# V of an attention unit ahead of the output's transposes, 18 norms' tiles on ScalarE, and five smaller moves

## The chip, the cores and the metric

One Trainium2 chip, eight cores. Each core runs the same program on its own part of the input (a batch and a stride of the sequence), without talking to the others. The metric is the device time of the slowest core in microseconds (us). Each core has TensorE (PE, matrix products and transposes), VectorE (DVE), ScalarE (ACT), GpSimd (POOL) and the queue of SyncE (SP) that issues the transfers. Each engine takes its instructions in program order; engines wait for each other by semaphores only, written by hand.

## The reference

The input is x, 2 x 2048 x 128. With LN a layer norm without weights:

```python
x = x + 0.5 * ffn0(LN(x))            # 8 experts, all on every token: silu(x Wg) * (x Wu) @ Wd
x = x + attention0(LN(x))            # 16 heads of 8, within each of 4 strides of the sequence
x = x + 0.5 * ffn0(LN(x))            # the same 8 experts again
x = x + 0.5 * moe1(LN(x))            # 16 experts of 64, top 2 of them, gate and up clamped
x = x + attention1(LN(x))            # weighted norms inside, in front and behind; 8 heads of 64, one k and v
x = x + 0.5 * moe1(LN(x))
```

Float32 products are made as three float16 products of high and low parts ("split"): a tensor T is held as TH and TL = T - TH.

## The kernel before

The core's 2048 tokens are four groups g of 512, each four tiles of 128 tokens (TG = 4). X holds the residual. PSUM has eight banks; C_BANK serves all transposes and projections in turn: `claim_c` makes each user wait until the one before it has been evacuated, in program order.

**Layer 0** is one loop over steps n. Steps 0 to 255 are the two FFN passes (8 blocks b of 32 steps, a block for a group): each step makes a gate product (three 128x512 matmuls at L315 to L317) in its first half and an up product in its second, then the down product of the step four before. SG (silu or tanh of the gate, ScalarE L637/L640, DVE L709), H = SG x up (DVE L721/L725), HH = high part (ScalarE L649), HL = H - HH (POOL L677) lead from one to the other. **Attention of layer 0** is woven into the same loop from step 67 on, as 16 units of 8 steps (a = n - 67): scores, their row maxima (MX, DVE L1754), exponentials (P, ScalarE L1681), products with V. The table A0 gives the step t of a unit in which each part comes: k and q, otr (the transposes of the output OS, L1626), v (V's product, then its evacuation by DVE, L1803), mt (the maxima's transposes, L1644). `att0_first_*` is called in a step's first half, behind gate and scores; `att0_second_*` in its second, behind up and down. Every fourth unit ends a group: turn (AOH, AOL L1783), project, bias, stats, apply and tr at the steps of C0.

**A norm** is: statistics (DVE, `norm_stats`), rstd (POOL, `norm_rstd`: L240, L264, L267), the four normalized tiles XN (DVE, `norm_apply`, L278), their transposes (PE, L290), XTH (ScalarE) and XTL (DVE L309). CF gives the steps of these parts behind the end of an FFN block, early_norm those of groups 1 to 3 at the start. p numbers the norm passes by what they feed: 0 the first FFN pass, 1 attention 0, 2 the second FFN pass, 3 the MoE, 4 attention 1, 5 the last MoE. In the trace the tiles are XNf for p = 0, 1 and 3, XNa for 2, XNm for 4 and 5.

**The MoE** works in rounds r of two halves, eight pairs of experts to a group: gate and up products, UC (ScalarE L1036/L1041, DVE L1106), SGM (ScalarE L1052), GB (DVE L1115), MH (DVE L1124), MHH (ScalarE L1030), MHL (POOL L1080, the last pair's by DVE L1097), down product. `CM` gives the rounds of a group's closing: evac (YTM, L1047), turn, add, stats, apply, tr, hi, lo, k, v. In a round POOL's `moe_pool` makes MHL in the first half and rstd in the second. FIRST is the span of groups 0 to 3, SECOND the one group of the last pass; `LAST_PAIR` is its last pair. Behind it come YTM, four transposes, the add to X and one DMA to `out`.

**Attention 1** has eight heads of 16 steps; a string for each head says how its probabilities are split: "a" PH by ScalarE and PL by POOL, "v" both by DVE (L1488, L1493), "f" not split, by float32 matmuls (L1363).

## Time and profile before

| | |
|---|---|
| median of 3 runs | 1084.87 us (1083.92 to 1084.96) |
| profiled execution | 1083.33 us |
| its span, slowest core (core 0) | 1081.3 us |
| spans of all cores | 1077.4 to 1081.3 us |
| PE busy | 972.1 us, 90% |
| DVE, ScalarE, POOL busy | 803.6, 680.9, 638.5 us (74%, 63%, 59%) |
| DMA | 12.00 MB, nearly all at the start |

The span runs from the first to the last instruction; 2.0 us of the execution lie around it. A row of the timeline gives an instruction's start and duration, and in brackets how long its engine had been idle and who ended that; durations of PE's rows overlap, so the distance of starts is the time that a matmul takes. Lines (L315) are those of the kernel before.

### The profile page before, as it was taken

What the parts mean: (1) busy time and instruction counts of PE and PEld (TensorE: products, weight loads), DVE (VectorE), ACT (ScalarE), POOL (GpSimd) and SP (SyncE); (2) the same over time, 40 slices, a digit from 0 to 9 for tenths busy, and PEclk for the clock granted to TensorE, in tenths of its full rate; (3) what the DMA queues carried; (4) which work ended last, traced back from release to release, by engine and by line L of the source; (5) the groups of instructions that cost most, each with busy time, mean ns of one, the idle gap of its engine ahead of it and who ended that gap; (6) DMA issues with size and microseconds to landing.
All of it is one profiled execution on the core that took longest, in us unless ns stands there. A gap on an engine that the chain in (4) does not pass through costs nothing. (4 is left out here: it accounts for less than half of the span.)

```text
span 1081.3 us, 18033 instructions; the slowest of 8 cores (1077.4 to 1081.3 us)
## 1 busy us (share of the span) xinstructions
PE 972.1 (90%) x6266; PEld 436.4 (40%) x6266; DVE 803.6 (74%) x1427; ACT 680.9 (63%) x1154; POOL 638.5 (59%) x655
## 2 busy tenths in 40 slices
PE   5899898999998998899889999999978779999986
PEld 2344333333333333333333344444434336656672
DVE  5888767877787789788887474665558888888666
ACT  5565446666656675666566755665656448787935
POOL 3887876545544555455643356664745338787833
PEclk9999999999999999999999999999999899999999
DMA  8410000000000000000000000000000000000000
GB/s 229 135 11 1 1 1 1 1 1 2 1 1 2 1 1 2 1 1 2 1 1 1 1 2 1 1 2 1 1 0 1 6 4 4 4 6 4 2 1 11
DMA packets 16714, 12.00 MB, mean 11 GB/s; under 512 B 4304, under 2 KB 13936, under 8 KB 16624
## 3 DMA queue, kind: packets, MB, share of 16 engines
q1 hardware_dynamic: 16624, 10.85, 3.9%
q8 instruction: 50, 0.82, 0.3%
q14 instruction: 40, 0.33, 0.1%
HBM read 10.06 MB, written 0.26 MB: 10 GB/s over the span
## 5 line engine op out<-in xcount | busy, mean ns | idle before, releaser
L677 POOL TENSOR_TENSOR HL<-H,HH 128x512 f16<-128x512 f32 x256 | 296.5, 1165 | 264.5 <-ACT HH L649 262.0
L649 ACT CAST HH<-H 128x512 f16<-128x512 f32 x256 | 158.0, 617 | 19.4 <-DVE H L721 19.2
L640 ACT ACTIVATE SG<-PS 128x512 f32<-128x512 f32 x127 | 75.9, 597 | 139.6 <-PE PS L317 139.2
L1754 DVE TENSOR_REDUCE MX<-PS 128x2 f32<-128x1024 f32 x128 | 156.2, 1220 | 9.8 <-PE PS L1593 9.8
L721 DVE SCALAR_TENSOR_TENSOR H<-SG,PS 128x512 f32<-128x512 f32 x129 | 87.8, 682 | 87.2 <-PE PS L317 45.0
L709 DVE SCALAR_TENSOR_TENSOR SG<-SG,PS 128x512 f32<-128x512 f32 x127 | 87.0, 685 | 79.9 <-ACT SG L640 79.0
L637 ACT ACTIVATE SG<-PS 128x512 f32<-128x512 f32 x129 | 76.8, 595 | 104.1 <-PE PS L317 103.8
L1469 POOL TENSOR_TENSOR PL<-P,PH 128x512 f16<-128x512 f32 x100 | 118.0, 1198 | 33.2 <-ACT PH L1440 30.1
L1681 ACT ACTIVATE P<-PS 128x1024 f32<-128x1024 f32 x128 | 130.5, 1020 | 0.5
L315 PE MATMUL PS<-XTH,WU 128*128 128x512 f16 x256 | 99.1, 387 | 8.3 <-DVE H L721 4.5
L315 PE MATMUL PS<-XTH,WG 128*128 128x512 f16 x256 | 98.3, 384 | 4.2 <-DVE SG L709 2.1
L315 PE MATMUL PS<-HH,WD 128*128 128x512 f16 x256 | 97.6, 381 | 3.0 <-POOL HL L677 2.4
L316 PE MATMUL PS<-XTL,WG 128*128 128x512 f16 x256 | 98.2, 384 | 0.0
L317 PE MATMUL PS<-XTH,WG 128*128 128x512 f16 x256 | 98.2, 383 | 0.0
L317 PE MATMUL PS<-XTH,WU 128*128 128x512 f16 x256 | 97.8, 382 | 0.0
L316 PE MATMUL PS<-XTL,WU 128*128 128x512 f16 x256 | 97.7, 382 | 0.0
L316 PE MATMUL PS<-HL,WD 128*128 128x512 f16 x256 | 97.5, 381 | 0.0
L317 PE MATMUL PS<-HH,WD 128*128 128x512 f16 x256 | 97.5, 381 | 0.0
L1271 DVE TENSOR_REDUCE MX<-PS 128x1 f32<-128x512 f32 x128 | 83.7, 684 | 16.8 <-PE PS L1263 16.3
L725 DVE TENSOR_TENSOR H<-SG,PS 128x512 f32<-128x512 f32 x127 | 86.2, 679 | 6.7 <-PE PS L317 5.7
L1436 ACT ACTIVATE P<-PS 128x512 f32<-128x512 f32 x119 | 72.0, 609 | 29.6 <-PE PS L1348 29.6
L1080 POOL TENSOR_TENSOR MHL<-MH,MHH 128x512 f16<-128x512 f32 x39 | 48.9, 1257 | 43.0 <-ACT MHH L1030 29.0
(276 smaller groups left out, 2071.7 us busy)
## 6 DMA issues: line engine op xcount, KB each, us to landing
WST<-in_L_ffn_Wg SPq DMA_DIRECT2D x8, 256.0 KB, 5.5
WST<-in_L_ffn_Wu SPq DMA_DIRECT2D x8, 256.0 KB, 5.4
WST<-in_L_ffn_Wd SPq DMA_DIRECT2D x8, 256.0 KB, 7.1
X<-in_L_attn_x SPq DMA_DIRECT2D x4, 256.0 KB, 7.9
RMD<-in_L_ffn_down_proj SPq DMA_DIRECT2D x1, 512.0 KB, 9.5
QB<-Q SPq DMA_DIRECT2D x8, 64.0 KB, 1.9
RWQ<-in_L_attn_Wq SPq DMA_DIRECT2D x1, 256.0 KB, 4.5
RWO<-in_L_attn_Wo SPq DMA_DIRECT2D x1, 256.0 KB, 6.9
```

Of the source, the lines that this page charges most:

```text
L315: nc.tensor.matmul(out, w[0], x[0], start=start, stop=False, **kw)
L316: nc.tensor.matmul(out, w[0], x[1], start=False, stop=False, **kw)
L317: return nc.tensor.matmul(out, w[1], x[0], start=False, stop=stop, **kw)
L649: nc.scalar.copy(HH[:, m % 4, :], H32[:, m % 4, :]).then_inc(s["hi"], 1)
L677: nc.gpsimd.tensor_tensor(HL[:, m % 4, :], H32[:, m % 4, :], HH[:, m % 4, :], ALU.subtract).then_inc(s["h"], 1)
L709: nc.vector.scalar_tensor_tensor(out=SG[:, n % 2, :], in0=SG[:, n % 2, :], scalar=1.0, in1=PS[:, ffn_bank(n, 0), :], op0=ALU.add, op1=ALU. ...
L721: nc.vector.scalar_tensor_tensor(out=H32[:, n % 4, :], in0=SG[:, n % 2, :], scalar=2.0, in1=PS[:, ffn_bank(n, 1), :], op0=ALU.mult, op1=AL ...
L725: nc.vector.tensor_tensor(H32[:, n % 4, :], SG[:, n % 2, :], PS[:, ffn_bank(n, 1), :], ALU.mult).then_inc(s["prod"], 1)
L1271: nc.vector.reduce_max(MX1[:, u % 4, i * NG + kc:i * NG + kc + 1], PS[:, M_BANK + t % 2, :], AX.X)\
L1469: nc.gpsimd.tensor_tensor(PL[:, st % RP, :], P1[:, st % 4, :], PH[:, st % RP, :], ALU.subtract).then_inc(s["plp"], 1)
L1681: nc.scalar.activation(P32[:, slot:slot + 2, :], PS[:, S0_BANK:S0_BANK + 2, :], ACT.Exp, scale=float(D0) ** -0.5).then_inc(s["p32"], 1)
L1754: nc.vector.reduce_max(MX[:, mu % 2, first:first + TG + 1:TG], PS[:, M0_BANK:M0_BANK + 2, :], AX.X)\
```

## The change

It has seven parts.

1. In a unit of attention 0, V's product moves from t=3, second half, to t=2, first half, and the output's transposes from t=2, first half, to t=2, second half. The code of `att0_first_pe`/`att0_second_pe` and of the two DVE functions changes places to match.
2. The normalized tiles of all norms for which `by_act` holds are made by ScalarE: (x - m) * rstd as rstd * x + (-m * rstd), with `scale` and `bias` read from tiles. POOL makes -m and -m * rstd behind rstd: two instructions more for each norm, the second behind a wait for the first two (the count of rstd's semaphore is now three a norm). In layer 0 the tiles stand on ScalarE one step after DVE's, ahead of that step's SG; in the MoE ahead of the closing's XTH, MHH and UC of the same round.
3. CF's tr goes from 15 to 14.
4. In the MoE, rstd moves on POOL from the second half of round r to the first half of round r+1, behind MHL.
5. MHL of the last pass's pair 5 (of 0 to 7), too, is made by DVE instead of POOL.
6. At the end YTM, the transposes (now over two banks), the add and the DMA are made in two halves of 256 columns.
7. In head 0 of attention 1 step 3 is "f" instead of "v".

DVE gets two waits in `norm_stats` (for the tiles and the factors of the norm before), and one before the last norm. The diff, cut:

```diff
@@ -124,6 +124,8 @@
                 self.rs = sb(f"RS{tag}", [P, TG])
+                self.nm = sb(f"NM{tag}", [P, TG])
+                self.mr = sb(f"MRS{tag}", [P, TG])
                 self.xn = sb(f"XN{tag}", [P, TG, C])
@@ -246,6 +248,9 @@
             r = nf(p, g)
+            if r:
+                v.wait_ge(chain(p).sem["xn"], r * TG)
+                v.wait_ge(chain(p).sem["rstd"], 3 * r)
             for i in range(TG):
@@ -266,11 +271,35 @@
                 .then_inc(chain(p).sem["rstd"], 1)
+            nc.gpsimd.tensor_scalar(chain(p).nm[:, :], chain(p).mv[:, :, 0], -1.0, None, ALU.mult)\
+                .then_inc(chain(p).sem["rstd"], 1)
+            pool.wait_ge(chain(p).sem["rstd"], 3 * r + 2)
+            nc.gpsimd.tensor_tensor(chain(p).mr[:, :], chain(p).nm[:, :], chain(p).rs[:, :], ALU.mult)\
+                .then_inc(chain(p).sem["rstd"], 1)
+
+        def by_act(p, g):
+
+            return p < 5 and (p, g) not in ((0, 0), (4, NG - 1))
+
+        def norm_apply_act(a, p, g):
+
+            if not by_act(p, g):
+                return
+            r = nf(p, g)
+            a.wait_ge(chain(p).sem["rstd"], 3 * r + 3)
+            if r:
+                a.wait_ge(chain(p).sem["xp"], r)
+            for i in range(TG):
+                nc.scalar.activation(chain(p).xn[:, i, :], X[:, g * TG + i, :], ACT.Identity,
+                                     bias=chain(p).mr[:, i:i + 1], scale=chain(p).rs[:, i:i + 1])\
+                    .then_inc(chain(p).sem["xn"], 1)

         def norm_apply(v, p, g):

+            if by_act(p, g):
+                return
             r = nf(p, g)
-            v.wait_ge(chain(p).sem["rstd"], r + 1)
+            v.wait_ge(chain(p).sem["rstd"], 3 * r + 1)
             if nf(p, g):
@@ -442,7 +471,7 @@
         MLEAD0, VLAG0, PRING = 12, 5, 6
-        A0 = dict(k=1, q=1, otr=2, v=3, m_nm=3, mt=4)
+        A0 = dict(k=1, q=1, otr=2, v=2, m_nm=3, mt=4)
         C0 = dict(turn=3, project=4, bias=5, stats=5, apply=7, tr=11)
@@ -452,7 +481,7 @@
         ATT_AT = 67
-        CF = dict(evac=4, turn=6, add=6, stats=7, apply=9, tr=15)
+        CF = dict(evac=4, turn=6, add=6, stats=7, apply=9, tr=14)
         CF_AFTER = dict(CF, tr=11)
@@ -629,6 +658,15 @@
                     norm_hi(a, 0, g, C_BANK)
+                g = early_norm(n - 1, "apply")
+                if g is not None:
+                    norm_apply_act(a, 0, g)
+                b = ffn_closing(n - 1, "apply")
+                if b is not None:
+                    norm_apply_act(a, *ffn_next(b))
+                g = att0_closing(n - 1 - ATT_AT, "apply")
+                if g is not None:
+                    norm_apply_act(a, 2, g)
                 if n < FFN_N:
@@ -893,7 +931,8 @@
         FIRST, SECOND = (0, NG), (NG, NG + 1)
-        LAST_PAIR = (NG + 1) * PAIRS - 1
+        HALVES = (slice(0, GT // 2), slice(GT // 2, GT))
+        LOW_BY_DVE = ((NG + 1) * PAIRS - 3, (NG + 1) * PAIRS - 1)
         CM = dict(evac=5, turn=6, add=6, stats=6, apply=7, tr=8, hi=8, lo=8, k=9, v=10)
@@ -989,9 +1028,10 @@
                                          start=part is BD[0], stop=False)
-                pe.wait_ge(s["h"], m + (m != LAST_PAIR))
-                if m == LAST_PAIR:
-                    pe.wait_ge(s["hlast"], 1)
+                if m in LOW_BY_DVE:
+                    pe.wait_ge(s["hlast"], LOW_BY_DVE.index(m) + 1)
+                else:
+                    pe.wait_ge(s["h"], m + 1 - (m > LOW_BY_DVE[0]))
                 split3(PS[:, MY_BANK, :], (MD[0][:, k, :], MD[1][:, k, :]), (MHH[:, m % 4, :], MHL[:, m % 4, :]),
@@ -1000,7 +1040,15 @@
             gi = moe_closing(r, span, "turn")
-            if gi is not None:
+            if gi is not None and span == SECOND:
+                claim_c(pe, s["x"], gi + 1)
+                for i in range(TG):
+                    if i % 2 == 0:
+                        pe.wait_ge(s["yt"], NG + 1 + i // 2)
+                    turn = nc.tensor.transpose(PS[:, (C_BANK, MG_BANK)[i // 2], i * P:(i + 1) * P], YTM[:, i * P:(i + 1) * P], ID32[:, :])
+                    if i % 2:
+                        turn.then_inc(s["ft"], 1)
+            elif gi is not None:
                 claim_c(pe, s["x"], gi + 1)
@@ -1044,7 +1092,8 @@
                 a.wait_ge(s["down"], PAIRS * (gi + 1))
-                nc.scalar.mul(YTM[:, :], PS[:, MY_BANK, :], 0.5 / ALPHA).then_inc(s["yt"], 1)
+                for part in HALVES if span == SECOND else (slice(0, GT),):
+                    nc.scalar.mul(YTM[:, part], PS[:, MY_BANK, part], 0.5 / ALPHA).then_inc(s["yt"], 1)
             if moe_live(r, span):
@@ -1057,6 +1106,9 @@
                 route_keep(a, s, gi, 0)
+            gi = moe_closing(r, span, "apply")
+            if gi is not None:
+                norm_apply_act(a, 4, gi)
             gi = moe_closing(r, span, "hi")
@@ -1073,25 +1125,25 @@
             m = r - HI_LAG[late_span(span)]
-            if half == 0 and moe_live(m, span) and m != LAST_PAIR:
+            if half == 0 and moe_live(m, span) and m not in LOW_BY_DVE:
...
+                gi = moe_closing(r - 1, span, "stats")
+                if gi is not None:
+                    norm_rstd(pool, 4, gi)
...
-            gi = moe_closing(r, span, "stats")
-            if gi is not None:
-                norm_rstd(pool, 4, gi)

         def moe_dve(v, s, r, half, span, kv):
             m = r - HI_LAG[late_span(span)]
-            if half == 0 and moe_live(m, span) and m == LAST_PAIR:
+            if half == 0 and moe_live(m, span) and m in LOW_BY_DVE:
                 v.wait_ge(s["hi"], m + 1)
@@ -1131,7 +1183,12 @@
             gi = moe_closing(r, span, "add")
-            if gi is not None:
+            if gi is not None and span == SECOND:
+                x = X[:, 0:TG, :].rearrange("p t c -> p (t c)")
+                for i, part in enumerate(HALVES):
+                    v.wait_ge(s["ft"], NG + 1 + i)
+                    nc.vector.tensor_tensor(x[:, part], x[:, part], PS[:, (C_BANK, MG_BANK)[i], part], ALU.add).then_inc(s["x"], 1)
+            elif gi is not None:
                 add_x(v, s, gi, C_BANK)
@@ -1212,6 +1269,8 @@
                 return "avaavafavafavaav"[st]
+            if u == 0:
+                return {3: "f", 8: "f", 13: "v"}.get(st, "a")
             return {3: "v", 13: "v", 8: "f"}.get(st, "a")
@@ -1526,6 +1585,7 @@
             v.wait_ge(s["wo"], ROUNDS)
+            v.wait_ge(chain(4).sem["rstd"], 3 * NG)
             carry_v()
@@ -1618,13 +1678,13 @@
                        xt(1, u // HEADGROUPS)).then_inc(s["kp"], 1)
-            u, t = unit_at(a, -UT)
-            if u is not None and t == A0["otr"]:
-                pe.wait_ge(s["oev"], u + 1)
-                claim_c(pe, s["post"], u + 1)
+            if u is not None and t == A0["v"]:
+                hg = u % HEADGROUPS
+                claim_c(pe, s["vf"], u + 1)
                 for i in range(TG):
-                    last = nc.tensor.transpose(PS[:, C_BANK, i * P:(i + 1) * P], OS[:, i * P:(i + 1) * P], ID32[:, :])
-                last.then_inc(s["otr"], 1)
+                    last = split3(PS[:, C_BANK, i * 32:(i + 1) * 32], xt_tile(1, u // HEADGROUPS, i),
+                                  [w[:, hg * 32:(hg + 1) * 32] for w in WV0])
+                last.then_inc(s["vp"], 1)
             g = att0_closing(a, "turn")
@@ -1652,13 +1712,13 @@
                        xt(1, u // HEADGROUPS)).then_inc(s["qp"], 1)
-            if u is not None and t == A0["v"]:
-                hg = u % HEADGROUPS
-                claim_c(pe, s["vf"], u + 1)
+            u, t = unit_at(a, -UT)
+            if u is not None and t == A0["otr"]:
+                pe.wait_ge(s["oev"], u + 1)
+                claim_c(pe, s["post"], u + 1)
                 for i in range(TG):
-                    last = split3(PS[:, C_BANK, i * 32:(i + 1) * 32], xt_tile(1, u // HEADGROUPS, i),
-                                  [w[:, hg * 32:(hg + 1) * 32] for w in WV0])
-                last.then_inc(s["vp"], 1)
+                    last = nc.tensor.transpose(PS[:, C_BANK, i * P:(i + 1) * P], OS[:, i * P:(i + 1) * P], ID32[:, :])
+                last.then_inc(s["otr"], 1)
             g = att0_closing(a, "project")
@@ -1764,6 +1824,33 @@

+            u, t = unit_at(a, 2 * UT)
+            if u is not None and t == A0["v"]:
+                v.wait_ge(s["vp"], u + 1)
+                if u >= 4:
+                    v.wait_ge(s["av"], (u - 3) * TG)
+                hg = u % HEADGROUPS
+                bias = BV0[:, hg * 32:(hg + 1) * 32].rearrange("p (o j d) -> p o j d", o=1, d=D0)
+                nc.vector.tensor_tensor(
+                    V0[:, u % 4, :, :, 0:D0],
+                    PS[:, C_BANK, 0:TG * 32].rearrange("p (t j d) -> p t j d", t=TG, d=D0),
+                    bias.broadcast_to([P, TG, HPU, D0]), ALU.add).then_inc(s["vf"], 1)
+            g = att0_closing(a, "turn")
+            if g is not None:
+                v.wait_ge(s["aohi"], g + 1)
+                nc.vector.tensor_tensor(AOL[:, :], PS[:, C_BANK, :], AOH[:, :], ALU.subtract)\
+                    .then_inc(s["aolo"], 1)
+            g = att0_closing(a, "tr")
+            if g is not None:
+                norm_lo(v, 2, g, C_BANK)
+            u, t = unit_at(a, UT)
+            if u is not None and t == A0["mt"]:
+                v.wait_ge(s["mt"], u + 1)
+                nc.vector.tensor_tensor(QA[:, u % 4, :], QA[:, u % 4, :], PS[:, C_BANK, :], ALU.add)\
+                    .then_inc(s["mrow"], 1)
+
+        def att0_second_dve(v, s, a):
+
             u, t = unit_at(a, -UT)
@@ -1892,9 +1952,11 @@

-            sp.wait_ge(moe_s["x"], NG + 1)
-            sp.dma_start(x_dram(d["out"], 0), X[:, 0:TG, :]).then_inc(out_done, 16)
-            sp.wait_ge(out_done, 16)
+            for i in range(2):
+                tiles = slice(i * TG // 2, (i + 1) * TG // 2)
+                sp.wait_ge(moe_s["x"], NG + 1 + i)
+                sp.dma_start(x_dram(d["out"], 0)[:, tiles, :], X[:, tiles, :]).then_inc(out_done, 16)
+            sp.wait_ge(out_done, 32)

```

(Left out: the same change of a wait's count before attention 1's first norm, and the removal of the moved pieces from `att0_second_dve`.)

## Rows read from the trace of the kernel before

**Rows 1.** The page's busy table: engine, busy us, share of the span, instructions.

```profile
PE 972.1 (90%) x6266; PEld 436.4 (40%) x6266; DVE 803.6 (74%) x1427; ACT 680.9 (63%) x1154; POOL 638.5 (59%) x655
```

**Rows 2.** View of waits, PE: waiting line, releaser: us in total, times, longest.

```profile
PE PS L315 <- DVE XTL L309: 6.7, 7, 1.4
...
PE PS L315 <- DVE AOL L1783: 4.0, 3, 1.3
...
PE PS L315 <- DVE H L725: 3.7, 10, 0.5
...
PE PS L1644 <- DVE V L1803: 2.4, 7, 0.4
```

**Rows 3.** Timeline, PE, first norms: start, us, instruction, [idle before, releaser].

```profile
30.79 0.63 PE L290 MATMUL PS<-ID,XNf 128*128 128x128 f32 x4 [2.26 <-issue]
...
32.16 0.63 PE L316 MATMUL PS<-XTL,WU 128*128 128x512 f16 x1
...
35.53 0.38 PE L315 MATMUL PS<-XTH,WU 128*128 128x512 f16 x1
...
50.65 0.63 PE L290 MATMUL PS<-ID,XNf 128*128 128x128 f32 x4 [2.01 <-issue]
...
68.10 0.63 PE L290 MATMUL PS<-ID,XNf 128*128 128x128 f32 x4 [1.28 <-issue]
```

**Rows 4.** Timeline, DVE, the same stretch.

```profile
26.18 4.50 DVE L278 TENSOR_SCALAR XNf<-X,MVf,RSf 128x128 f32<-128x128 f32 x4
```

**Rows 5.** Groups by line and shape, ScalarE: busy us, mean ns, idle before.

```profile
L628 ACT ACTIVATE YT<-PS 128x512 f32<-128x512 f32 x8 | 4.8, 597 | 1.1 <-PE PS L317 1.1
...
L1071 ACT CAST V<-PS 128x256 f16<-128x256 f32 x4 | 1.5, 374 | 5.4 <-PE PS L317 5.4
```

**Rows 6.** Groups by line and shape, POOL.

```profile
L264 POOL TENSOR_SCALAR VEf<-MVf 128x4 f32<-128x4 f32 x12 | 2.3, 193 | 0.8
```

**Rows 7.** Timeline, DVE, first norm of attention.

```profile
107.60 6.43 DVE L278 TENSOR_SCALAR XNf<-X,MVf,RSf 128x128 f32<-128x128 f32 x4 [0.23 <-POOL RSf L267]
```

**Rows 8.** Timeline, POOL, the same stretch.

```profile
113.92 1.15 POOL L677 TENSOR_TENSOR HL<-H,HH 128x512 f16<-128x512 f32 x1
```

**Rows 9.** Timeline, DVE, attention units.

```profile
214.76 0.67 DVE L725 TENSOR_TENSOR H<-SG,PS 128x512 f32<-128x512 f32 x1
...
290.91 1.22 DVE L1754 TENSOR_REDUCE MX<-PS 128x2 f32<-128x1024 f32 x1
```

**Rows 10.** Timeline, PE, the same units.

```profile
216.00 0.38 PE L315 MATMUL PS<-XTH,WU 128*128 128x512 f16 x1
...
291.47 0.38 PE L317 MATMUL PS<-HH,WD 128*128 128x512 f16 x1
```

**Rows 11.** Timeline, PE, six places from 644 on.

```profile
645.61 0.39 PE L315 MATMUL PS<-XTH,WU 128*128 128x512 f16 x1 [1.12 <-DVE H L721]
...
731.17 0.39 PE L315 MATMUL PS<-XTH,MU 128*128 128x512 f16 x1 [2.41 <-DVE UC L1106]
...
808.19 1.09 PE L290 MATMUL PS<-ID,XNf 128*128 128x128 f32 x4 [2.59 <-issue]
...
823.87 0.39 PE L315 MATMUL PS<-MHH,MD 128*128 128x512 f16 x1 [1.78 <-POOL MHL L1080]
...
890.00 0.39 PE L1263 MATMUL PS<-KA,Q 128*128 128x512 f16 x1 [0.80 <-DVE MX L1271]
...
1077.19 0.63 PE L335 MATMUL PS<-ID,YTM 128*128 128x128 f32 x4 [0.78 <-ACT YTM L1047]
```

**Rows 12.** Timeline, ScalarE, last FFN norm and group 1 of the MoE.

```profile
806.50 0.72 ACT L1041 ACTIVATE UC<-UC,MOST 128x512 f32<-128x512 f32 x1
...
825.46 0.78 ACT L298 ACTIVATE XA<-PS,NB,NW 128x512 f32<-128x512 f32 x1 [0.37 <-PE PS L290]
```

**Rows 13.** Timeline, POOL, group 1 of the MoE.

```profile
822.66 1.15 POOL L1080 TENSOR_TENSOR MHL<-MH,MHH 128x512 f16<-128x512 f32 x1
```

**Rows 14.** Timeline, DVE, the end.

```profile
1074.56 0.88 DVE L1097 TENSOR_TENSOR MHL<-MH,MHH 128x512 f16<-128x512 f32 x1 [0.68 <-ACT MHH L1030]
```

More of the change, by code:

```diff
@@ L1404, in att1_pe @@
             keep_warm(22)
-            pe.wait_ge(chain(5).sem["rstd"], nf(5, 0) + 1)
+            pe.wait_ge(chain(5).sem["rstd"], 3 * nf(5, 0) + 1)
             keep_warm(16)
@@ L1765, in att0_first_dve @@
         def att0_first_dve(v, s, a):
-            u, t = unit_at(a, -UT)
-            if u is not None and t == A0["otr"]:
-                hg = u % HEADGROUPS
-                o = PS[:, C_BANK, :].rearrange("p (t j d) -> p t j d", t=TG, d=32)
-                rc = RC[:, 0:TG * HPU].rearrange("p (t j o) -> p t j o", t=TG, o=1)
-                v.wait_ge(s["otr"], u + 1)
-                nc.vector.reciprocal(rc, o[:, :, :, D0:D0 + 1]).then_inc(s["rc"], 1)
-                v.wait_ge(s["rc"], u + 1)
-                if hg == 0 and u:
-                    v.wait_ge(s["aot"], u // HEADGROUPS)
+            u, t = unit_at(a, 2 * UT)
[3 more added lines that the diff above has]
+                    v.wait_ge(s["av"], (u - 3) * TG)
+                hg = u % HEADGROUPS
+                bias = BV0[:, hg * 32:(hg + 1) * 32].rearrange("p (o j d) -> p o j d", o=1, d=D0)
                 nc.vector.tensor_tensor(
-                    AO[:, :, hg * 32:(hg + 1) * 32].rearrange("p t (j d) -> p t j d", d=D0),
-                    o[:, :, :, 0:D0], rc.broadcast_to([P, TG, HPU, D0]), ALU.mult).then_inc(s["post"], 1)
+                    V0[:, u % 4, :, :, 0:D0],
+                    PS[:, C_BANK, 0:TG * 32].rearrange("p (t j d) -> p t j d", t=TG, d=D0),
+                    bias.broadcast_to([P, TG, HPU, D0]), ALU.add).then_inc(s["vf"], 1)
             g = att0_closing(a, "turn")
@@ L1794, in att0_second_dve @@
         def att0_second_dve(v, s, a):
-            u, t = unit_at(a, 2 * UT)
-            if u is not None and t == A0["v"]:
-                v.wait_ge(s["vp"], u + 1)
-                if u >= 4:
-                    v.wait_ge(s["av"], (u - 3) * TG)
-                hg = u % HEADGROUPS
-                bias = BV0[:, hg * 32:(hg + 1) * 32].rearrange("p (o j d) -> p o j d", o=1, d=D0)
+            u, t = unit_at(a, -UT)
+            if u is not None and t == A0["otr"]:
+                hg = u % HEADGROUPS
+                o = PS[:, C_BANK, :].rearrange("p (t j d) -> p t j d", t=TG, d=32)
+                rc = RC[:, 0:TG * HPU].rearrange("p (t j o) -> p t j o", t=TG, o=1)
+                v.wait_ge(s["otr"], u + 1)
+                nc.vector.reciprocal(rc, o[:, :, :, D0:D0 + 1]).then_inc(s["rc"], 1)
+                v.wait_ge(s["rc"], u + 1)
+                if hg == 0 and u:
+                    v.wait_ge(s["aot"], u // HEADGROUPS)
                 nc.vector.tensor_tensor(
-                    V0[:, u % 4, :, :, 0:D0],
-                    PS[:, C_BANK, 0:TG * 32].rearrange("p (t j d) -> p t j d", t=TG, d=D0),
-                    bias.broadcast_to([P, TG, HPU, D0]), ALU.add).then_inc(s["vf"], 1)
+                    AO[:, :, hg * 32:(hg + 1) * 32].rearrange("p t (j d) -> p t j d", d=D0),
+                    o[:, :, :, 0:D0], rc.broadcast_to([P, TG, HPU, D0]), ALU.mult).then_inc(s["post"], 1)
             g = att0_closing(a, "project")
```

## Prediction

> **What bounds the kernel now.** Every core does the same, so one core's trace tells all. I read the page's busy table first: TensorE (PE) works 90% of the span [rows 1], no other engine over three quarters, so only PE's idle time and its slow stretches can be won. The view of waits then sorts PE's idle time by what ended it [rows 2]: the reader is to see that no single wait carries it; the two waits most frequent in step with an attention unit (H of L725, V of L1803) are short. The timeline of PE over the first norms [rows 3] gives the second price of a gap: after the 2.26 us gap at 28.5 the matmuls are listed at 0.63 instead of 0.38 us from 32.16 to 35.53, eight of them 0.43 us apart instead of 0.22. That is the clock at its lower level, 1.2 against 2.4 GHz, and costs 1.7 us; the gaps of 2.01 and 1.28 us [rows 3] brought none. So I go through the change site by site, and ask at each which wait ends last.
>
> **Normalized tiles on ScalarE.** Words say 15 norms; the code's condition moves 18 (3 early, 8 between FFN blocks, 4 in attention, 3 of the MoE). Each has 4 tiles of 128x128. On DVE the four took 4.50 us at the first early norm [rows 4], since each tile stood behind a POOL instruction. ScalarE's price isn't in the trace. A 128x512 activation with two pointers takes 0.78 [rows 12], a plain one 0.60, a 128x256 one 0.37 [rows 5]. So a pointer costs some 0.09, 256 columns 0.22, and a 128x128 tile with two pointers 0.37 - 0.11 + 0.18 = 0.44 us; overlapping by 0.1, four make an estimated 1.5 us. Bounds: 4 x 0.26 = 1.1 (pointers free) and 4 x 0.48 = 1.9 (no overlap). DVE's 4.50 us against an estimated 1.5 decides where POOL works beside DVE. The Trainium skill speaks against the move ("ScalarE: Activation LUTs", Rules for kernel authors: multiply and add belong on VectorE, not on ScalarE); by it nothing would be won at these norms and the sum would lose its 11 us of early norms and block 7; the trace disagrees here. The same page (What ACT_TABLE_LOAD costs) prices an activation at 186 ns, 0.833 ns a column and 93 ns a pointer, less 93 ns overlap: 1.64 us for four tiles, 0.1 more at each site. Each norm also gets two small POOL instructions of about 0.2 us [rows 6] with their hand-over, +0.55 us for what follows on POOL.
>
> Early norms: PE's gaps of 2.26, 2.01 and 1.28 [rows 3] wait for the transposes' input. With ScalarE's 1.5 in the place of 4.5 the first goes with its slow stretch (2.26 + 1.7, less 0.5 because HL stands 0.55 later on POOL: -3.5), the second -2.0, the third -1.3: **-6.8** (-4 if half of each stays, to -7.5).
>
> First norm of attention, about 107: here DVE's four tiles take 6.43 us [rows 7]. But POOL's HL at 113.92 [rows 8] comes behind pieces of weights of 2.1 us each, and PE needs it whatever DVE does; POOL gets 0.55 more work. Naively the wait for H (1.3 us) goes; I take **+0.5** (down to -3.7).
>
> End of block 7: PE waits 2.41 us until 731.17 [rows 11] for UC behind the four tiles; a slow stretch follows (1.7). ScalarE is free there, so both go: **-4.3** (the two and a shorter chain to the next gate; -3 to -4.5). The last norm of attention stands at 645, where PE waits 1.12 us [rows 11] for H behind the tiles; ScalarE's own wait for rstd will hold up HH instead: **-0.3** (0 to -1.1).
>
> Last FFN norm: PE waits until 808.19 [rows 11], rstd then being ready two us before, at 806.1. ScalarE is in UC until 806.50 + 0.72 = 7.22 [rows 12], then 1.5 to 808.8: **+0.65** (0 to +1).
>
> MoE, where the factor (rstd) goes behind MHL. Group 0: nothing waits. Group 1: today rstd's instructions (1.5 us), then MHL 822.66 to 823.8 [rows 13], PE idle until 823.87 after 1.78 us [rows 11]. In the other order MHL runs from 821.15, so that gap goes (-1.5), but rstd with its two followers is done at 822.3 + 1.5 + 0.55 = 824.4. ScalarE waits for it at the head of its queue, and behind it stand MHH, two UC, SGM and XA. XA is at 825.46 today [rows 12], then at about 828.5, and with the same steps behind it the k product comes 3.1 later: net **+3.3** (+1 to +4.5). PE then idles over 2 us at a time, as before slow stretches [rows 3]: **+1.5** (0 to +3). Group 2: its 3 us gap shrinks, its k product stays where XA allows: **0** (±1.5).
>
> **V ahead of O's transposes.** Both use the one C bank, claimed in order: whoever comes second waits until the first is evacuated. Today the transposes come in the first half of the step t=2, and V in t=3. Now V goes first and its evacuation (0.28 us) stands on DVE behind MX, 290.91 to 292.13 [rows 9]. PE would be through with its matmuls at 291.47 + 0.22 = 291.69 [rows 10] and waits until 292.4 and the signal: a stall of **0.9 us**, in 13 of 16 units. What it may give back: the waits for H of L725 (3.7 us, 10 times) and for V at L1644 (2.4, 7 times) [rows 2], about 0.4 each, when PE comes later anyway. But DVE's chain gate, SG, MX, MT, H hangs on PE's gate matmul: it moves by the stall and a longer AO step, 1.2 us. H, today from 214.76 for 0.67 [rows 9], ends at 216.6, and the up product comes at 216.7 instead of 216.00 [rows 10]: **+0.69** for each of six plain units, +4.1. Units with a closing differ: where the waits for AOL (1.3, 3 times [rows 2]) are part of the shift disappears in them, +0.4 x 3 = +1.2; where PE waits for XTL (1.4 at most [rows 2]) the step moves one ahead (tr 15 to 14) and off V, -0.5 x 3 = -1.5; the first two units have a wait of their own before V or YT, which goes (-1.1); DVE without 16 tiles of attention, -0.6; units without V, -0.3. Sum **+1.8** (-10 to +9).
>
> **One more split of head 0's.** PH and PL (0.43 and 1.43 us) leave DVE near 890, where PE waits 0.80 [rows 11] and 0.42 for MX; its fp32 matmuls cost 0.33: **-0.7** (-1.5 to +0.3).
>
> **End in halves, one more MHL by DVE.** Today PE is through at 1076.41, YTM, transposes at 1077.19 [rows 11], add and DMA follow. Halves overlap evacuation, turn and add: -0.6 at most, -0.45 taken; the output's DMA behind it stays. MHL on DVE takes 0.88 [rows 14], and delays the GB behind it, and with it the next products: +0.9. Sum **+0.45** (-0.5 to +1).
>
> **Sum:** -6.8 +0.5 -4.3 -0.3 +0.65 +4.8 +0 +1.8 -0.7 +0.45 = **-3.9 us**. The profiled execution took 1083.33 us (span 1081.3 and 2.0 around it), so 1079.4; the median, 1084.87, lies 1.5 above it: **1081.0 us**.
>
> **Rivals.**
> A. *V ahead works.* If V's evacuation isn't late on PE (DVE reads the bank before MX in practice, or PE comes to it later than I have it), there is no stall and 13 units give back 0.45 + 0.36: -10 instead of +1.8, **1069 us**. For it: these two waits recur in nearly every unit. Against it: MX is in front of V's evacuation in DVE's program, and ends 0.4 after PE is there.
> B. *The stall isn't refunded* (slower). PE pays 0.9 in 13 units, the H and V waits stay since DVE's chain shifts with PE: +11.7 instead of +1.8. With the other parts at -5.7 that is +6.0: **1091 us**. The change becomes slower than the noise from (5.7 + 2.2)/13 = 0.61 us for a unit on; I have 0.14 on average but 0.69 in the plain ones. For it: six units stand there already.
> C. *The tiles move and nothing is won.* ScalarE stands at the head of its queue for rstd also at the early norms and block 7, and delays HH and the gate's SG as DVE did UC. Half of the 11.1 us is lost: 1086.5; with the attention at zero **1085 us**, no change. Against it: ScalarE is the less busy engine, and its program puts the tiles one step after DVE's.
> D. *POOL is freed.* DVE's four tiles at 107 take 6.43 us where POOL is busy throughout [rows 7, 8]: one engine holds the other off. If DVE's tiles hold off POOL as well, HL near 107 comes earlier once they are gone, and -3.7 takes the place of +0.5: **1077 us**. HL at 113.92 has its usual 1.15 us right behind them [rows 8], which speaks against it. The Trainium skill says ("SBUF — State Buffer", SBUF: two separate sides) that DVE and GpSimd share a pair of ports as an exclusive lock, and that the loser waits in full; DVE's side of it agrees with these rows.
>
> **How the numbers follow.** Forecast 0.44, A 0.16, B 0.20, C 0.13, D 0.07. A measurement of this kernel tells about 0.2%, 2.2 us, from no change. Of the forecast 0.37 lies on the faster side, 0.07 within; A and D are faster; B slower; C mostly the same, 0.02 slower. Faster 0.60, same 0.18, slower 0.22. The bounds of the forecast alone (block 7, MoE, first norms) make 1076 to 1086. To leave out no more than two in ten, the range reaches most of the way to A and to B: 1071 to 1090.
>
> **What would show it.** Early norms: no PE gap over 1 us at 28, 48 and 66, and no slow matmuls at 32. Attention: PE's wait for V at the transposes L1626 or their successor, 0.9 us, about 13 times, and the waits for H down. Block 7: no gap at 731. MoE: ScalarE's first tile of group 1 some 2 us after today's MHH, k at 832 instead of 829. End: YTM in two. The prediction is wrong if the sum over attention is beyond ±5 us, or if the early norms still show DVE's gaps under ScalarE's name.

## The result, and the profile after

The changed kernel takes 1082.6 us (median of 14 runs) against 1085.7 of the kernel before on the same chips: ratio 0.9971, 95% interval 0.9963 to 0.9979, so 3.1 us faster (2.3 to 4.0). The forecast was 1081.0 us, its range 1071 to 1090. In some executions of either kernel (5 of 14 before, 3 of 14 changed) two or more cores ran at a lower granted clock and ended some 20 us or more late; the ratio leaves these executions out.

The page of the changed kernel, slowest core (core 7, span 1080.5 us), its busy table, answers to [rows 1]:

```profile
PE 973.9 (90%) x6266; PEld 437.2 (40%) x6266; DVE 755.1 (70%) x1355; ACT 707.4 (65%) x1227; POOL 646.9 (60%) x696
```

DVE has 48 us less, ScalarE 27 and POOL 8 more. PE is as busy as before. What ended its idle time stands in the view of waits of the changed kernel (line, releaser: us in total, times, longest), which answers to [rows 2]. The three products of a split are now at L344 to L346, the output's transposes at L1720, V's evacuation at L1834, HL at L715, MHL at L1132:

```profile
PE PS L1720 <- DVE V L1834: 10.4, 13, 0.8
...
PE PS L319 <- issue: 8.9, 3, 3.3
PE PS L344 <- POOL HL L715: 8.6, 7, 2.5
...
PE PS L344 <- POOL MHL L1132: 6.6, 7, 2.7
...
PE PS L344 <- DVE H L763: 0.7, 3, 0.3
```

The first row is new and the largest of all: 13 waits of 0.8 us for V's evacuation. The waits for H in attention fell from 3.7 to 0.7 us.

To place the gains, each landmark is a matmul that both kernels have (a step's gate product, a round's), its start taken on every core of the profiled execution. The table gives the median over the eight cores of each stretch's length, less that of the kernel before, us. "Order undone", "V first" and the others are the experiments below. A slow stretch is, as in the prediction, a row of matmuls 0.43 us apart instead of 0.22; each costs 0.21 us.

```
stretch (landmarks)                after  order undone  V first  MoE tiles DVE  tiles only   best
start to step 8                    -0.47      -0.05      -1.27       -0.93         -0.34    -0.06
steps 8 to 24, early norms         -3.98      -3.98      -3.98       -3.97         -3.97    -3.98
steps 40 to 48, 1st attention norm +0.58      +0.58      +0.58       +0.58         +0.58    -0.06
steps 48 to 67                     +0.04      +0.58      +0.04       +0.29         +0.23    +0.54
steps 67 to 200, attention         +1.33      +0.29     -12.67       +1.33         +0.26   -12.67
steps 200 to 208                   -0.40      -0.41      -0.41       -0.41         -0.41    -0.42
steps 232 to 238, block 7          -4.17      -4.17      -4.17       -4.17         -4.17    -4.16
MoE rounds 19 to 24                +0.71      +0.70      +0.70       +0.71         +0.71    +0.02
MoE rounds 24 to 28, group 1       +3.08      +3.81      +3.08       +0.50         +2.52    +1.45
round 28 to head 0's first q, k    +0.57      +1.54      +0.29       -0.53         +1.78    +0.91
head 0 and 8 steps                 +0.16      +0.19      +0.49       +0.41         +1.24    +0.22
last four down products, to end    +1.23      +1.44      +0.99       +1.18         +0.01    -0.63
```

Adding all stretches gives -1.3 for the changed kernel, not -3.1: the profiled execution of before was 2.4 us under its later median, that of after 0.4. Single stretches are sharper than the totals, since those without a slow stretch of the clock repeat within 0.1 us on every core. The first row is not one of them: the code up to step 40 is the same in the first three columns, and the row goes from -1.27 to -0.05.

**Early norms.** Timeline of PE, changed kernel, core 7, [rows 3]'s places (the second and the third gap are alike, 0.51 us at 44 and 61):

```profile
25.89 0.39 PE L344 MATMUL PS<-HH,WD 128*128 128x512 f16 x1 [2.55 <-POOL HL L715]
26.34 0.63 PE L346 MATMUL PS<-HH,WD 128*128 128x512 f16 x1
...
60.90 0.39 PE L344 MATMUL PS<-HH,WD 128*128 128x512 f16 x1 [0.51 <-POOL HL L715]
```

The rows before were core 0's. PE of core 7 before has at the same place

```profile
24.96 0.39 PE L315 MATMUL PS<-HH,WD 128*128 128x512 f16 x1 [1.58 <-POOL HL L677]
```

The first HL on POOL, core 7, before and then changed, behind the second of the two new instructions:

```profile
23.75 1.15 POOL L677 TENSOR_TENSOR HL<-H,HH 128x512 f16<-128x512 f32 x1
```

```profile
24.07 0.20 POOL L277 TENSOR_TENSOR MRSf<-NMf,RSf 128x4 f32<-128x4 f32 x1
24.22 1.62 POOL L715 TENSOR_TENSOR HL<-H,HH 128x512 f16<-128x512 f32 x1
```

The tiles on ScalarE:

```profile
24.30 1.65 ACT L293 ACTIVATE XNf<-X,MRSf,RSf 128x128 f32<-128x128 f32 x4 [0.86 <-POOL MRSf L277]
```

The waits for the tiles are gone (no L319 there), but PE waits for HL. At the first norm that wait isn't new: seven of the eight cores before had 1.58 us of it (core 0, the one shown in [rows 3], had not), and the change makes it 2.55 on six cores, 0.97 more. HL starts 0.47 later, behind POOL's two instructions, and its row is 0.47 longer; why it is longer isn't shown. At the second and third norm 0.51 us are new. The slow stretch stood near 48 us, behind the second norm's gap, on six cores before, near 32 on core 0 alone, and nowhere on core 3; changed, it stands behind the gap of 2.55 on four cores (7 or 8 matmuls), and on the other four it isn't there. ScalarE's four tiles took 1.65 us where DVE's took 4.50 [rows 4]. By groups (busy us, mean ns):

```profile
L293 ACT ACTIVATE XNf<-X,MRSf,RSf 128x128 f32<-128x128 f32 x44 | 18.1, 484 | 3.1 <-POOL MRSf L277 3.1
L293 ACT ACTIVATE XNa<-X,MRSa,RSa 128x128 f32<-128x128 f32 x16 | 6.6, 484 | 1.6 <-POOL MRSa L277 1.6
L293 ACT ACTIVATE XNm<-X,MRSm,RSm 128x128 f32<-128x128 f32 x12 | 4.9, 483 | 8.2 <-POOL MRSm L277 8.2
```

44, 16 and 12 tiles are 18 norms: the mean is 483 or 484 ns in all three groups, whatever POOL does beside them. The Trainium skill's price ("ScalarE: Activation LUTs", What ACT_TABLE_LOAD costs) gave an estimate of 1.64 us for four; the 1.65 measured agrees.

**Attention.** DVE and PE of the changed kernel in one unit, [rows 9, 10]'s counterparts:

```profile
204.60 1.22 DVE L1814 TENSOR_REDUCE MX<-PS 128x2 f32<-128x1024 f32 x1
205.74 0.28 DVE L1834 TENSOR_TENSOR V<-PS,BV 128x128 f32<-128x128 f32 x1
```

```profile
204.98 0.38 PE L346 MATMUL PS<-HH,WD 128*128 128x512 f16 x1
206.16 0.63 PE L1720 MATMUL PS<-ID,OS 128*128 128x128 f32 x4 [0.80 <-DVE V L1834]
```

PE is through at 205.4 and waits for an evacuation of 0.28 us that stands behind 1.22 us of MX.

**MoE, group 1.** DVE, ScalarE, then PE:

```profile
816.00 0.93 DVE L1176 SCALAR_TENSOR_TENSOR MH<-UC,GB 128x512 f32<-128x512 f32 x1
```

```profile
818.93 1.65 ACT L293 ACTIVATE XNm<-X,MRSm,RSm 128x128 f32<-128x128 f32 x4 [5.00 <-POOL MRSm L277]
820.48 0.60 ACT L1078 CAST MHH<-MH 128x512 f16<-128x512 f32 x1
...
822.90 0.77 ACT L327 ACTIVATE XA<-PS,NB,NW 128x512 f32<-128x512 f32 x1
```

```profile
820.67 0.63 PE L319 MATMUL PS<-ID,XNm 128*128 128x128 f32 x4 [3.19 <-issue]
...
826.34 0.38 PE L344 MATMUL PS<-XTH,WK 128*128 128x512 f16 x1 [0.55 <-ACT S L922]
```

ScalarE stands idle for 5.00 us at the head of its queue, waiting for POOL's factor, and MHH, UC (two), SGM and XA run behind the tiles. MHH's input MH was ready at 816.93, 3.5 us before MHH ran. The gap of 1.78 before MHL's product [rows 11] is down to 0.19.

**The end.** PE and DVE:

```profile
1069.50 0.39 PE L344 MATMUL PS<-MHH,MD 128*128 128x512 f16 x1 [0.52 <-POOL MHL L1132]
1073.71 0.39 PE L344 MATMUL PS<-MHH,MD 128*128 128x512 f16 x1 [2.74 <-POOL MHL L1132]
1076.57 1.09 PE L1048 MATMUL PS<-ID,YTM 128*128 128x128 f32 x4 [0.57 <-ACT YTM L1096]
```

```profile
1069.12 0.88 DVE L1149 TENSOR_TENSOR MHL<-MH,MHH 128x512 f16<-128x512 f32 x1 [0.68 <-ACT MHH L1078]
1069.92 0.68 DVE L1167 SCALAR_TENSOR_TENSOR GB<-SGM,PS 128x512 f32<-128x512 f32 x1
```

MHL of pair 5 costs DVE a wait of 0.68 and 0.88 us ahead of the next GB and MH.

### The profile page after: what moved, and what is told of

Read it like the earlier page. It is cut to its first block and busy times, and to the rows that moved or that the text cites. A ratio compares the mean times of both kernels' runs of the same rounds, so it can differ in the third digit from the quotient of the medians.

```text
span 1080.5 us, 18094 instructions; the slowest of 8 cores (1077.1 to 1080.5 us)
## 1 busy us (share of the span) xinstructions
PE 973.9 (90%) x6266; PEld 437.2 (40%) x6266; DVE 755.1 (70%) x1355; ACT 707.4 (65%) x1227; POOL 646.9 (60%) x696
## 5 line engine op out<-in xcount | busy, mean ns | idle before, releaser
L715 POOL TENSOR_TENSOR HL<-H,HH 128x512 f16<-128x512 f32 x256 | 299.7, 1177 | 252.0 <-ACT HH L687 245.6
L344 PE MATMUL PS<-HH,WD 128*128 128x512 f16 x256 | 97.3, 380 | 8.9 <-POOL HL L715 8.6
L344 PE MATMUL PS<-XTH,WG 128*128 128x512 f16 x256 | 97.9, 382 | 5.3 <-DVE SG L747 3.6
L344 PE MATMUL PS<-XTH,WU 128*128 128x512 f16 x256 | 98.8, 386 | 2.2 <-DVE H L759 1.4
L346 PE MATMUL PS<-XTH,WU 128*128 128x512 f16 x256 | 97.8, 382 | 0.0
L346 PE MATMUL PS<-XTH,WG 128*128 128x512 f16 x256 | 97.8, 382 | 0.0
L346 PE MATMUL PS<-HH,WD 128*128 128x512 f16 x256 | 97.3, 380 | 0.0
L1132 POOL TENSOR_TENSOR MHL<-MH,MHH 128x512 f16<-128x512 f32 x38 | 47.2, 1242 | 49.1 <-ACT MHH L1078 35.5
```

What stands on the lines that cost most here:

```text
L344: nc.tensor.matmul(out, w[0], x[0], start=start, stop=False, **kw)
L346: return nc.tensor.matmul(out, w[1], x[0], start=False, stop=stop, **kw)
L715: nc.gpsimd.tensor_tensor(HL[:, m % 4, :], H32[:, m % 4, :], HH[:, m % 4, :], ALU.subtract).then_inc(s["h"], 1)
```

## The experiments

**1. The order of V and O's transposes undone.** `A0` with v=3, the code of the four functions as before, `tr=15`; all else as changed.

> The changed kernel, with V back at t=3 behind O's transposes, the block norm's tr back at 15, all other parts kept. Theory (the stall of 0.8 us in 13 units is mostly refunded by the waits for H and V that go, as in the trace of the changed kernel, where attention as a whole lost 1.7 to 2.0 us): about 1.8 us faster than the changed kernel, 1080.8 us; PE's 13 waits for V ahead of the transposes go, the waits for H (0.45) and V (0.36) come back. Rival (the stall isn't refunded): 9 us faster, 1073 us. Rival (V ahead gains in sum, the loss in attention has another cause): slower than the changed kernel by 2 us or more.

Measured: 1082.9 us, ratio 0.9974 (0.9963 to 0.9985), no difference to the changed kernel; the 1.8 us of the theory don't show in the time. In the table attention is 1.0 us shorter than with the change; the 13 waits for V are gone and H's are back:

```profile
PE PS L344 <- DVE H L763: 3.7, 10, 0.4
```

The idle time of PE in attention is 2.0 us shorter (the gaps of a core add up to 32.9 us, or 33.2 on one, against 34.9), as the theory has it. But all eight cores have a slow stretch of 5 or 6 matmuls near 410 us, where the changed kernel has none in attention, and it takes half of that back.

The MoE from round 24 to head 0 is 1.7 us longer. The gap ahead of group 1's transposes is the same 3.19 us; seven cores have a gap of 0.9 us ahead of it that the changed kernel hasn't, and a longer slow stretch of the clock behind it, whose first and last full rows on core 5 are

```profile
822.25 0.63 PE L344 MATMUL PS<-XTH,MG 128*128 128x512 f16 x1
...
825.24 0.63 PE L345 MATMUL PS<-MHL,MD 128*128 128x512 f16 x1
```

It is 8 or 9 matmuls long on seven cores, where the changed kernel has 5 to 8. So the order itself, as it stands, costs 1.0 us where it acts (2.0 of waits less the slow stretch), and this is lost behind it; the first rival (stall not refunded) and the second (order gains) both fall.

**2. V's evacuation ahead of the row maxima.**

```diff
+        def att0_v_dve(v, s, a):     # V's evacuation, taken out of att0_first_dve
...
                 if not by_silu(n):
+                    att0_v_dve(v, sa, n - ATT_AT)
                     att0_pairs_dve(v, sa, n - ATT_AT)
```

(and likewise where `by_silu` holds.)

> The changed kernel, with DVE's evacuation of V ahead of the row maxima (MX) of the same step instead of behind them; nothing else. Theory (PE waits for V only because its evacuation stands behind MX's 1.22 us): the 13 waits of 0.8 us go, MX comes 0.28 later in these steps alone, and the gaps of 0.45 and 0.36 us stay away: 8 to 12 us faster than the changed kernel, about 1072 us. Rival (DVE's chain gate, SG, MX, MT, H sets the pace, whatever PE waits for): the waits move to H and to the maxima's transposes, at most 2 us faster, 1081 us or more.

Measured: 1068.31 us, ratio 0.9843 (0.983 to 0.9857): 14.3 us below the changed kernel, more than forecast. DVE and PE:

```profile
203.15 0.28 DVE L1836 TENSOR_TENSOR V<-PS,BV 128x128 f32<-128x128 f32 x1
203.35 1.22 DVE L1816 TENSOR_REDUCE MX<-PS 128x2 f32<-128x1024 f32 x1
204.48 0.68 DVE L765 TENSOR_TENSOR H<-SG,PS 128x512 f32<-128x512 f32 x1
```

```profile
203.74 0.60 PE L1722 MATMUL PS<-ID,OS 128*128 128x128 f32 x4
```

V is evacuated while PE makes the down product, the transposes follow it without a gap, H follows MX at once, and the 13 waits are gone. Attention is 14.0 us shorter than with the change (-12.67 against +1.33). PE's gaps account for 11.6 of them (23.3 against 34.9): 10.4 for V, 1.8 each for AOL and XTL, which had been late by the shift of DVE's chain, less 2.6 for AO, which are new. The rest lies between matmuls without a gap that the view lists. The cause of the stall is shown, and the second theory (the chain sets the pace in any case) falls.

**3. The MoE's tiles back on DVE.** `by_act`: `p < 4 and (p, g) != (0, 0)`.

> The changed kernel, with the tiles of the three MoE norms (p = 4) back on DVE; the other 15 norms stay on ScalarE, and rstd stays behind MHL. Theory (ScalarE's wait for rstd at the head of its queue holds up MHH, UC, SGM and XA in group 1's closing, 3.3 us): 3 us faster, 1079.5 us, and the new PE gap of 3.2 us ahead of group 1's transposes shrinks. Rival (rstd behind MHL is what makes the closing late): within 0.7 us of the changed kernel, the gap stays.

Measured: 1079.76 us, ratio 0.9942 (0.9927 to 0.9956), 2.8 us faster. PE's gap ahead of the transposes:

```profile
820.52 0.63 PE L319 MATMUL PS<-ID,XNm 128*128 128x128 f32 x4 [2.19 <-issue]
```

MHH, which ran at 820.48 behind the tiles, 3.5 us after its MH, now follows MH at once, and DVE makes the four tiles in 1.13 us:

```profile
817.85 0.62 ACT L1078 CAST MHH<-MH 128x512 f16<-128x512 f32 x1 [3.00 <-DVE MH L1176]
```

```profile
819.29 1.13 DVE L307 TENSOR_SCALAR XNm<-X,MVm,RSm 128x128 f32<-128x128 f32 x4 [1.48 <-POOL RSm L272]
```

That is less than ScalarE's 1.65: here POOL has only short instructions beside the tiles, at the early norms it had HL of 1.15 us, one after the other.

In the table group 1 goes from +3.08 to +0.50 and the stretch behind from +0.57 to -0.53. ScalarE's wait at the head of its queue is the cause; the rival (rstd's place) is left with at most 0.5.

**4. rstd ahead of MHL again, tiles on DVE.** `norm_rstd` back in the second half of `moe_pool`.

> The changed kernel, with the three MoE norms' tiles on DVE and, in addition, rstd ahead of MHL again in POOL's program; to be read against the same with rstd behind MHL. Theory (MHL first ends PE's wait for the down product, rstd late delays the transposes by as much): group 1's closing within 0.5 us of that run, only the places of PE's gaps change. Rival (rstd behind MHL gains what its gap was, 1.5 us): 1.5 us longer.

Measured: one execution, 1079.68 us; group 1 +0.23 against +0.50 of experiment 3. PE's gap is ahead of the down product again:

```profile
817.11 0.61 PE L344 MATMUL PS<-MHH,MD 128*128 128x512 f16 x1 [2.02 <-POOL MHL L1132]
```

On six of the eight cores the gap there is 2.1 to 2.4 us, like that of 2.2 ahead of the transposes in experiment 3. From round 22 to 8 steps behind head 0 the two differ by less than 0.1 us. rstd's move is worth nothing: it exchanges one gap for another.

**5. Pair 5's MHL back on POOL.** `LOW_BY_DVE = ((NG + 1) * PAIRS - 1,)`.

> The changed kernel, with MHL of pair 5 of the last pass back on POOL (only the last pair's by DVE). Theory (DVE's 0.9 us wait and subtraction ahead of GB and MH delay the last two down products: gap of 2.7 us at 1068): 1.3 us faster, 1081.3 us, and PE's gaps there are 0.5 to 0.7 again. Rival (the two halves of the end cost it): the end stays within 0.3 us.

Measured: 1080.37 us, ratio 0.9949 (0.9936 to 0.9963): 2.2 us faster by the medians. From the last four down products to the end the table's stretch is -0.63 instead of +1.23, so the move cost 1.86 us, and the halves alone gain 0.63. PE's gaps at the end are those of before:

```profile
1070.04 0.39 PE L344 MATMUL PS<-MHH,MD 128*128 128x512 f16 x1 [0.53 <-POOL MHL L1132]
...
1073.17 0.39 PE L344 MATMUL PS<-MHH,MD 128*128 128x512 f16 x1 [0.74 <-POOL MHL L1132]
1075.20 0.63 PE L1048 MATMUL PS<-ID,YTM 128*128 128x128 f32 x4 [0.56 <-ACT YTM L1096]
```

**6. ScalarE's tiles alone.** The kernel before with part 2 of the change only.

> The kernel before, with ScalarE making the tiles of the 18 norms and POOL the two small instructions for each, and nothing else of the change (V, tr, rstd's place in the MoE, pair 5, the end and head 0 as before). Theory (parts add up by their places): early norms -4.4, first norm of attention +0.6, block 7 -4.2, last FFN norm +0.8, MoE group 1 +2.6, together about -4.6 us against the kernel before; 1081 us with its median at 1085.7. Rival (ScalarE's tiles hold up its own queue in attention too): attention longer by 2 us or more, 1083 us.

Measured: 1080.88 us, ratio 0.9957 (0.9942 to 0.9972): 4.7 us faster than before, by the medians more than the whole change's 3.1, though the two intervals overlap. Attention is 0.3 us longer, not 2: the rival falls. Together the other parts of the change (V's order, rstd's place, pair 5, the halves, "f") gain nothing.

**7. The first norm of attention on DVE.** `by_act` without (1, 0), POOL's two instructions only for ScalarE's norms.

> The changed kernel, with the first norm of attention (near 107 us) back on DVE, and POOL's two small instructions left out for the norms that aren't ScalarE's. Theory (PE waits there for POOL, and the change only lengthened POOL's work): the stretch around it is 0.6 us shorter again, as long as in the kernel before, though DVE's tiles take 6 us. Rival (DVE's tiles held POOL off, ScalarE frees it): the stretch gets longer by 1 us or more than in the changed kernel, since PE waits for H behind DVE's tiles.

Measured: steps 40 to 48 as long as before (-0.05 instead of +0.58). DVE and PE (core 0):

```profile
102.75 6.45 DVE L310 TENSOR_SCALAR XNf<-X,MVf,RSf 128x128 f32<-128x128 f32 x4 [0.25 <-POOL RSf L272]
```

```profile
107.09 0.39 PE L347 MATMUL PS<-HH,WD 128*128 128x512 f16 x1 [1.07 <-POOL HL L718]
109.85 0.39 PE L347 MATMUL PS<-XTH,WU 128*128 128x512 f16 x1 [1.29 <-DVE H L762]
```

DVE's tiles take 6.45 us and still cost less than two instructions of 0.2 us on POOL. And with DVE's tiles gone, in the changed kernel, POOL's HLs there aren't shorter than the 1.15 us of [rows 8]; the last two take 1.33:

```profile
106.61 1.33 POOL L715 TENSOR_TENSOR HL<-H,HH 128x512 f16<-128x512 f32 x1
...
109.98 1.33 POOL L715 TENSOR_TENSOR HL<-H,HH 128x512 f16<-128x512 f32 x1
```

So DVE's tiles hadn't held it off, and the -3.7 us of rival D didn't come: it falls.

**8. The negated mean by DVE.** `nm` is made by `nc.vector.tensor_scalar` behind `bn_aggr`, POOL keeps `mr`.

> The changed kernel, with the negated mean made by DVE right behind the statistics, beside POOL's work, so that POOL has one small instruction more for each norm instead of two. Theory (what is left of the early gaps, 1.2, 0.5 and 0.5 us, is HL coming late behind POOL's two instructions): these gaps shrink by about 0.3 each, the one near 107 us too; about 1.2 us faster than the changed kernel, 1081.4 us. Rival (the gaps wait for ScalarE's tiles in front of HH): they stay as they are, 1082.6 us.

Measured: 1100.85 us, not the 1081.4 of the theory. In all four executions two to four cores, not the same ones each time, are some 20 us late, so only the others can be compared. On core 4 the view of waits from 26 to 120 us has, for the changed kernel and then for this one,

```profile
PE PS L344 <- POOL HL L715: 8.0, 6, 2.6
```

```profile
PE PS L347 <- POOL HL L718: 3.9, 3, 1.3
```

The three that are left are those near 107 us; the first early gap, 2.55 us with the change, is

```profile
24.83 0.39 PE L347 MATMUL PS<-HH,WD 128*128 128x512 f16 x1 [1.41 <-POOL HL L718]
```

and the other two are gone. PE's wait there is for POOL, as the theory has it, but the gaps shrink by more than the 0.3 expected at each: 1.14, 0.51 and 0.51. Not all of that is the instruction taken off: POOL's rstd takes 1.02 us in this run instead of 1.46, and the HL behind it 1.15 instead of 1.62. The time of the whole can't be read from this run. The windows of core 0, one of the late ones, show (us, busy times of PE, PEld, DVE, ACT, POOL, then PE's clock):

```profile
40.00:60.00 20.00, 20.00 (x79) 8.60 (x78) 12.11 (x24) 14.41 (x29) 15.64 (x18) 0.81 0.19 28
...
```

From 40 to 60 us PE makes 79 matmuls at 0.81 and from 60 to 80 it makes 80, where core 4 makes 98 and 94 at 1.00.

**9. Head 0 with "v" again.** The two lines for u == 0 taken out.

> The changed kernel, with step 3 of head 0 in attention 1 split by DVE again ("v" for "f"). Theory (the two instructions taken off DVE and the fp32 matmuls about cancel, since the stretch of head 0 became 0.2 us longer, not 0.7 shorter): the two stretches of head 0 and the one behind it, together, within 0.3 us of the changed kernel's. Rival (as forecast, "f" gains 0.7): 0.7 us longer.

Measured: one execution, 1082.83 us. Head 0 and the 8 steps behind it are +0.72 against the kernel before, with "f" +0.16, so "f" gains 0.56. The theory written for this run misses, and the forecast's 0.7 was nearly right. With "v", PE's two gaps for MX are 0.80 and 0.43 on six cores, as [rows 11] has them at 890 and behind; with "f" one of 0.34 is left. That the stretch is no shorter than before in spite of this is ascribed to how it begins, which isn't shown.

**10. The parts that gain.** V first, and back to DVE or POOL what lost.

```diff
-            return p < 5 and (p, g) not in ((0, 0), (4, NG - 1))
+            return p < 4 and (p, g) not in ((0, 0), (1, 0), (3, NG - 1))
...
-        LOW_BY_DVE = ((NG + 1) * PAIRS - 3, (NG + 1) * PAIRS - 1)
+        LOW_BY_DVE = ((NG + 1) * PAIRS - 1,)
```

> The kernel with V's evacuation ahead of the row maxima, and in addition the MoE's three norms, the first of attention and the last FFN norm back on DVE (without POOL's two small instructions for these), and MHL of pair 5 back on POOL. Theory (the parts add): 1068.3 - 2.6 - 0.6 - 0.8 - 1.9 = about 1062.5 us. Rival (what is won in the MoE is given back at the start of attention 1, where another wait ends last): 1065 us or more.

Measured: 1063.21 us, ratio 0.9793 (0.9779 to 0.9806), 22.3 us faster than the kernel before and 19.4 faster than the change. The parts add within 1 us of the 1062.5 expected: what this version has more than expected lies between rounds 24 and head 0 (+2.4 together, against -0.0 in experiment 3), where slow stretches of 4 to 7 matmuls stand on six cores near 805 us and of up to 9 near 835.

**11. The same with the negated mean by DVE.**

> The kernel with V's evacuation first and the five norms and pair 5 taken back, and the negated mean made by DVE. In the run of the changed kernel with this edit the early gaps closed, and cores of which PE had none left went on at a granted clock of 0.81 from about 30 to 190 us, for 20 us of loss. Theory (the clock falls because PE has no gap left there): the same here, some cores at 0.81 over that stretch, in every run, 1080 to 1084 us. Rival (a state of that one chip and hour): undisturbed cores only, 1061 to 1062 us.

Measured: 1061.3 and 1061.65 us in the two executions without late cores, 1.7 below experiment 10, which ran on another chip; in the other three two to four cores were late by 16 us or more. The theory, the same in every run, falls: in the execution of 1061.3 us PE is busy without a gap from 26 to 86 us on all eight cores, at a granted clock of 1.00. So to have no gap there isn't enough to bring the 0.81. Whether it makes it likelier stays open: of the nine executions with this edit (experiments 8 and 11) seven had late cores, of the five of experiment 10 none, of the 46 of the kernel before fourteen. Experiment 10 is the version to keep.

## Why the forecast held, point by point

- **Early norms, forecast -6.8 (-4 to -7.5), measured -4.4.** The tiles' waits go, as forecast, but the term is mis-sized. "Less 0.5 because HL stands 0.55 later on POOL" was taken once; the wait for HL grows by 0.97 us at the first norm and by 0.51 at each of the others, 1.5 us more. The slow stretch of 1.7 was taken to go; the rows read were core 0's, the only core with it at that place, and four cores of the changed kernel have it still, behind the gap of 2.55. The prediction's own sign, no gap over 1 us at 28 and no slow matmuls, wasn't met there. The 0.47 of the first row of the table is in the 4.4 and is uncertain by some 0.6.
- **First norm of attention, forecast +0.5, measured +0.58.** POOL's queue sets it (experiment 7).
- **Attention, forecast +1.8 (-10 to +9), measured +1.33.** Against cores 0 and 3 before, the two without a slow stretch in attention (461.0 and 461.2 us, changed 463.0 to 463.2), it is +1.9. The stall was forecast at 0.9 us in 13 units and is 0.80 in 13; a plain unit's +0.69 is +0.62 in six units. The refund is what was forecast: H's waits from 3.7 to 0.7 us. Rival A forecast 1069 us if V's evacuation weren't late, and the order that makes it so gives 1068.3 (experiment 2).
- **645 us, forecast -0.3, measured -0.40. Block 7, forecast -4.3, measured -4.17. Last FFN norm, forecast +0.65, measured +0.71.**
- **MoE, group 1, forecast +3.3 and +1.5, measured +3.08.** The k product is 3.3 us late (826.34 against 828.91 less the 5.85 won until round 23 between these two cores), as forecast. The slow stretch came too, but not on top: the stretch is 17.05 to 17.07 us long on all eight cores, whether 5 or 8 matmuls are slow; that PE waits for what follows XA anyway is the likely reason. Group 2 and what follows, forecast 0, measured +0.6.
- **Head 0, forecast -0.7, measured -0.56** by experiment 9 for the part itself; the stretch as a whole is +0.16.
- **End, forecast +0.45, measured +1.23.** Mis-sized: MHL on DVE costs 1.86, not 0.9. Its 0.88 was counted, DVE's wait of 0.68 for MHH ahead of it wasn't; the halves gain 0.63, not 0.45.

Terms too hopeful (early norms by 2.4, head 0 by 0.9, end by 0.8, group 2 and what follows by 0.6) and one too dark (MoE by 1.7) partly cancelled. The forecast was for the profiled execution, and there the sum of the stretches is -1.3, and 1083.33 to 1082.23 us is -1.1, against -3.9. That the timed -3.1 comes so near is luck: the profiled execution of before lay 2.4 us under its later median, not 1.5 as the forecast took it.

## What to carry to other kernels

When a step is moved ahead and another now waits for its evacuation, look where that evacuation stands in the evacuating engine's program, not how long it takes: 0.28 us behind 1.22 cost 10.4 us over 13 units, and moving its call ahead put it right. Work moved to an idle engine is only free if its inputs are there when the in-order queue reaches it; in the MoE the idle ScalarE waited 5 us for a factor with five instructions behind it, the first of which could have run 3.5 us earlier. And count helper instructions at every site where they stand ahead of the bound: where PE waited for HL behind them, two of 0.2 us on POOL went with 0.5 to 1 us at each of the first four norms.

## What was not expected of the hardware

The slow stretches of TensorE's clock (1.2 GHz, matmuls 0.43 us apart) behind the same gap of 3.19 us differ in length, 5 to 9 matmuls between kernels and cores, with all work ahead of it shifted by a microsecond or two; the one of the early norms stands on some cores and not on others of the same execution. So what is won at one place can be returned at another: 1.7 us in experiment 1, 2.4 in experiment 10. A slow stretch read on one core has to be looked for on all of them before its price is counted. And PE, busy without a gap for 60 us, ran at a granted clock of 0.81 on core 0 of experiment 8 and at 1.00 on all cores of experiment 11; what sets the 0.81 off stays open.
